# The normalising of the first stage moved one chunk later, and the sequence loop of the second stage written out

### What is the reference?

```python
xn = _layernorm(x, axis=-1)
x = x + attn(xn, Wq, Wk, Wv, Wo) + ffn(xn, w_router, w_gate, w_up, w_down, w_sh_gate, w_sh_up, w_sh_down)

# attn: q, k, v = xn W^T in 16 heads of 32; rope(q), rope(k)
attn = softmax(where(causal, -inf, q @ k.T / sqrt(32)))
out = (attn @ v) @ Wo.T

# ffn, over all 4096 tokens
logits = xf @ w_router.T
top_vals, top_idx = top_k(logits, 4);  w_tok = softmax(top_vals)
# each of 64 experts takes the first 64 tokens of its list
y = (silu(x_ec @ w_gate) * (x_ec @ w_up)) @ w_down      # 512 -> 384 -> 512
combined = scatter_add(y * w_ec) + (silu(xf @ w_sh_gate) * (xf @ w_sh_up)) @ w_sh_down
```

### What does the change do?

In VectorE's program of stage one, the normalising of the next sequence goes from behind the first gated chunk to behind the second; the search of the best experts and the second gated chunk now come ahead of it. In stage two, the sequences' numbers are Python integers for all eight, where they were a loop register for six of them: every step is written out in each engine's program.

```diff
                 if after:
                     statistics(i + u, 1 - u)
                 gate(0)
-                if after:
-                    normalize(i + u, 1 - u)
                 dve.wait_ge(tp_full, full)
...
                 dve.wait_ge(ex_in, START + n + 1)
                 gate(1)
+                if after:
+                    normalize(i + u, 1 - u)
                 gate(2)
...
         def all_steps(step, eng):
 
-            for g in range(NG):
-                step(0, g)
-            with nc.Fori(1, B - 1, engines=bass.OrderedEngineSet([eng.engine]), hint_back_edge=True) as i:
+            for i in range(B):
                 for g in range(NG):
                     step(i, g)
-            for g in range(NG):
-                step(B - 1, g)
```

### What does the profiler show before the change?

How to read it: one execution, slowest core, us unless ns; L and a number is a source line. 1 busy time by engine, 2 the same in 40 slices (tenths; PEclk the granted TensorE clock), 3 DMA queues, 4 the chain that set the end, 5 groups by cost and what they waited for, 6 DMA issues and landing times.

```text
span 1380.3 us, 26399 instructions
## 1 busy us (share of the span) xinstructions
PE 1286.6 (93%) x8280; PEld 816.6 (59%) x8280; DVE 800.2 (58%) x2814; ACT 649.9 (47%) x1765; POOL 466.6 (34%) x763
## 2 busy tenths in 40 slices
PE   5989898876899999999999999999999999989986
PEld 4877777664445565566556555655665565546544
DVE  5777776755167545644664576456446744754551
ACT  3212121212366546655565565466446554654562
POOL 1345454454223223323332333233233323322323
PEclk9999999998999999999999999999999999999987
DMA  6232323115475557656764765576558646654622
GB/s 212 91 122 92 122 92 119 66 52 149 162 253 177 164 156 222 210 164 140 237 196 150 182 186 160 160 205 198 162 148 249 203 151 150 218 155 153 180 58 38
DMA packets 141971, 217.60 MB, mean 158 GB/s; under 512 B 21105, under 2 KB 88433, under 8 KB 141889
## 3 DMA queue, kind: packets, MB, share of 16 engines
q1 hardware_dynamic: 125344, 191.24, 40.8%
q0 software_dynamic: 16576, 25.74, 11.5%
HBM read 183.25 MB, written 33.98 MB: 157 GB/s over the span
## 4 chain that ended last, share of the span: by engine, by line
PE 69%; DVE 3%; issue 2%; POOL 2%; DMA 1%; ACT 0%; DVEq 0%; SPq 0%; POOLq 0%
PE ring L56 19%; PE ring L1351 8%; PE ea L1269 7%; PE ring L1286 7%; PE ring L1336 6%; PE eb L1269 6%; PE ring L1322 6%; PE o_bank L1381 5%; PE ring L1357 2%; DVE shift_t L1170 2%; PE ea L1391 1%; POOL slots L82 1%; PE ea L1367 1%; PE ring L1297 1%; PE eb L1277 1%
## 5 line engine op out<-in xcount | busy, mean ns | idle before, releaser
L1023 ACT ACTIVATE wide<-wide,bias 128x128 f32<-128x128 f32 (+2 forms) x384 | 217.2, 571 | 200.8 <-DVE bias L1154 200.8
L868 POOL TENSOR_TENSOR pool_idle<-pool_zero 128x1 f32<-128x1 f32 x288 | 66.9, 233 | 689.0 <-ACT prob L1005 250.0
L1005 ACT ACTIVATE prob<-ring 128x512 f32<-128x512 f32 (+1 forms) x384 | 171.0, 532 | 75.8 <-PE ring L1357 75.6
L1148 DVE CUSTOM_DVE_ANT_0 wide<-ring,mask 128x128 f32<-128x128 f32 (+2 forms) x384 | 172.9, 509 | 22.1 <-issue 19.5
L82 POOL DMA_INDIRECT slots<-entry,row_u x128 | 134.2, 1048 | 37.3 <-issue 37.2
L1351 PE MATMUL ring<-qk 32*128 32x512 f32 (+3 forms) x1024 | 120.8, 478 | 22.1 <-DVE shift_t L1170 20.0
L56 PE MATMUL ring<-xT_h,w_h 128*128 128x512 f32 x256 | 108.2, 423 | 8.7 <-POOLq L853 6.7
L1269 PE MATMUL ea<-wgu,xeT 128*64 128x384 f32 x512 | 107.5, 498 | 1.9 <-ACT xeT L958 1.9
L1336 PE MATMUL ring<-qk 32*128 32x512 f32 (+3 forms) x1024 | 101.4, 472 | 7.8 <-DVE peak L1148 4.2
L1269 PE MATMUL eb<-wgu,xeT 128*64 128x384 f32 x512 | 104.3, 486 | 0.0
L1351 PEld LDWEIGHTS ring<-qk 32*128 32x128 f32 x1024 | 60.6, 187 | 72.4 <-issue 40.3
(11 more groups left out here) (171 smaller groups left out, 2610.1 us busy)
## 6 DMA issues: line engine op xcount, KB each, us to landing
wgu<-in_w_gate SPq DMA_DIRECT2D x128, 384.0 KB, 4.6
wgu<-in_w_up SPq DMA_DIRECT2D x128, 384.0 KB, 5.1
wdn<-in_w_down SPq DMA_DIRECT2D x64, 768.0 KB, 6.9
x_in<-in_x SPq DMA_DIRECT2D x8, 1024.0 KB, 5.7
xn_rows<-xn SPq DMA_DIRECT2D x8, 1024.0 KB, 4.3
out_rows<-y_out SPq DMA_DIRECT2D x32, 256.0 KB, 2.0
out_rows<-x_rows POOLq DMA_DIRECT2D x32, 256.0 KB, 4.2
x_rows<-xn_rows SPq DMA_DIRECT2D x7, 1024.0 KB, 10.9
```

Of the source, the lines that this page charges most:

```text
L1005: nc.scalar.activation(prob[:, h, KOFF[first]:KOFF[first] + width], bank_of("t", g, u, h)[:, 0:width], ACT.Exp, scale=SCALE)\
L1023: last = nc.scalar.activation(part, part, ACT.Exp, bias=bias[:, PLACE[t], h:h + 1], scale=SCALE, accum_out=total[:, PLACE[t], h:h + 1])
L1148: last = nc.vector.tensor_tensor_reduce(out=kept(u, h)[:, col:col + width], in0=part, in1=mask[:, S - width:S], scale=1.0, scalar=-3e38, o ...
```

### What were the times without the change?

| what | value |
|---|---|
| time, median of 3 runs | 1381.02 us (1380.64 to 1382.99) |
| the profiled execution | 1381.9 us, span 1380.3 us |
| mean granted TensorE clock | 0.969 of full speed |
| PE (TensorE matmul) busy | 1286.6 us, 93% of the span |
| DVE (VectorE) busy | 800.2 us, 58% |
| ACT (ScalarE) busy | 649.9 us, 47% |
| POOL (GpSimd) busy | 466.6 us, 34% |
| instructions traced | 26399 |
| instruction fetches, two queues | 26 packets with 0.43 MB and 25 packets with 0.20 MB |

### What happened to the run time?

Run time went down by 3.3%.

The changed kernel takes 1335.12 us (median, 1333.44 to 1339.51) where the kernel before took 1380.83 us (four executions of each): the ratio is 0.9669, 95% interval 0.9653 to 0.9685. The forecast was 1358 us, 1347 to 1373 us: the direction was right, and the win is twice as large, 45.7 us for 23 us.

A forecast was written before the change was run, and what follows sets the result against it. The prediction took TensorE to bound the first stage, resting before each down product. It counted 21 us won there and 2 us in the second stage: 1381 - 23 gives 1358 us, range 1347 to 1373 us.

The forecast's parts named there:

- Stage one, 21 us forecast: First stage: search and second gated chunk done inside VectorE's wait for rstd; 29 us over seven sequences, counted as 21 us.
- The gaps: First stage, TensorE's rests before the down product: 1.4 us won in one sequence of a pair, 2.8 us in the other.
- the clock: First stage, nine to twelve slow products behind each gap: 0.2 us on each, 1.8 and 2.4 us, if the clock holds.
- the 8 us taken off: First stage: 29 us over seven sequences counted as 21 us, since the new short gap may keep some products slow.
- Stage two, 2 us forecast: Second stage written out: loop ends and register values leave the queues, 2 us won; TensorE's 20.0 us wait for shift_t stays.
- The way to a slower time: Longer code: some 50 additional fetches at about 1 us each stall TensorE, a loss near 1408 us; chance of slower 0.08.

### Why was the forecast right in direction and half in size?

**The main cause of the outcome.** The largest part of the 45.7 us, some 27 us, comes from stage one: VectorE stood still at normalising until GpSimd's reciprocal deviation (rstd) came, with work queued behind it that TensorE needed, the expert search and the second gated chunk. With the normalising alone moved the kernel took 1353.32 us, ratio 0.9808 (0.9777 to 0.9838). With the old order kept, and GpSimd working rstd out two entries of the experts' lists sooner, it took 1355.8 us, ratio 0.9813 (0.9795 to 0.983), so the wait itself is shown to be the cause. The other 18 to 19 us come from writing out stage two, and there the forecast failed.

**Stage one, 21 us forecast, 26.7 us measured.** The mechanism was right: the search and the second chunk fit inside the wait for rstd, and TensorE's transposes were to start 0.7 us late (0.85 us measured, in place of rests of 2.0 to 2.4 us in one sequence of a pair and 3.5 us in the other). The gaps were put at 14.7 us over seven sequences; TensorE's waits went from 18.2 us (15.0 for hT_l, the low part of the gated hidden values, and 3.2 for the search) to 5.9 us (5.1 for the normalised input, 0.8 for hT_l), so 12.3 us. The remaining 14.4 us of the 26.7 are put down to the clock by difference, against 14.7 us forecast; a granted clock of 0.93 in place of 1.00 over 235 us makes about 16 us if TensorE bounds them, which fits. What was wrong is the 8 us taken off because the new short gap might keep some products slow: it kept none slow, and the granted clock was 1.00 from 35 to 270 us.

**Stage two, 2 us forecast, 19.2 us measured between the first and the last step's copy of shift_t, the softmax shifts.** This is the step that failed: the forecast named what the change takes away, loop ends and register values, but priced both at 2 us together. It took the largest wait of TensorE there, for shift_t, found that the change leaves it, and concluded that little could be won. The wait was indeed left (20.0 us before, 17.7 us after). The loop's cost was elsewhere:

- 11.6 us are 0.51 us in each of 23 looped steps. With TensorE alone looped again a step costs 0.38 us, with VectorE alone 0.135 us. TensorE's part is mostly one place: the wait values of the four heads are worked out in registers between their matmuls, so these start 0.113 us apart where they otherwise start 0.007 us apart, and the group behind them begins 0.31 us later. With those waits taken ahead of the heads, the loop kept, 0.31 us a step came back. These 0.31 us are counted as busy, and so a list of waits can't show them. VectorE's part is at the scaling of the experts' output, which begins 0.20 us later behind two register instructions and which TensorE's next projection waits for.
- 6.5 us are the loop's end, where VectorE issued nothing for 4.57 us; with VectorE alone looped the stop came back (4.32 us, step 28 7.4 us longer), with TensorE alone looped it did not. TensorE's waits before did hold its effect, 4.2 us in two waits for the score maxima that VectorE makes, the longest 3.4 us, and the forecast gave it no term. Of the 6.5 us, 3.4 are that wait, 0.5 are what a loop's step costs anyway, and at most 1.7 are the 3.4 us at half the clock that followed the wait; the rest is open. From the loop's first pass to the stop there is no instruction fetch, and two fall into the stop. One of them is on the queue that carries VectorE's code, as the counts show: with VectorE alone looped queue q14 has 37 fetches for 50, with TensorE alone looped q8 has 26 for 62, and the other queue keeps its count each time. That VectorE waited for its fetch is inferred from this, and no run here supplied the code sooner without removing the loop.
- 1.6 us are in the last step, where the clock was at its lower level for 3.4 us in the kernel before; the first sequence takes 0.6 us more than before. No run was given to these.

The kernel before already held the price: its written-out steps and its looped ones do the same work, and from the second to the third copy of shift_t in the last sequence, which is written out, it took 27.83 us, while the loop's like steps took 28.33 us.

**The way to a slower time** was that longer code arrives late and stalls TensorE. It did not happen: there are 112 fetches for 51, so 61 more where some 50 were expected, and the one wait of TensorE for nothing but issue is 3.0 us where it was 3.1 us. The page "Runtime: NRT & Kernel Launch" of the Trainium skill, under Instruction fetch mechanics, says that the fetch of straight code is mostly hidden, and that a taken branch to code outside the part held breaks the prefetch and stalls. The trace agrees with the first by these numbers. For the second it has no case: no fetch falls on the back edges of this loop (which is built with a hint for them), and no stop is seen there; the stop is at the loop's end.

### What carries over to other kernels?

When an engine waits in the middle of its program, look at what stands behind the wait and who needs that: here either moving the waiting operation back or feeding it sooner was worth 2% of the time. Before pricing the writing out of a loop, compare a looped step with a like step that is already written out, by the times between two marks, and not by the list of waits: short stretches between matmuls that could run side by side count as busy. Where a loop must stay, take waits with register values ahead of a group of such matmuls, not between them, and fewer of them: the run that did both won back 7.2 us within the loop.

### What did the runs show of the hardware that was not expected?

- With one register instruction between two matmuls of different 32-row groups their starts were 0.113 us apart here; without it they are recorded 0.007 us apart.
- Shortly behind the end of its loop VectorE stopped for 4.2 to 4.6 us in every kernel that looped it, although the code that follows stands in straight order: 4.57 us in the kernel before, 4.4 us with the normalising alone moved, 4.32 us with VectorE alone looped. With its program written out it did not.
- In the first stage the granted clock stood at 1.00 from 35 to 270 us where TensorE's rests were 1.5 us at most. Each rest of 2.0 to 2.4 us went with 3.4 us at the lower level, and each pair of 1.0 and 2.5 us with 6.8 us. Between these the length alone does not settle it: a rest of 1.56 us in the kernel before was followed by 3.4 us at the lower level, one of 1.60 us in the kernel with rstd sooner by none.
